# Last layer of a four-layer kernel: turned projections of queries and keys, and another order of its attention

### What does this kernel compute?

```python
def _rope(x):                      # pairs of neighbours within a head
    x0, x1 = (x[..., 0::2], x[..., 1::2])
    o0 = x0 * cos - x1 * sin
    o1 = x1 * cos + x0 * sin
    return jnp.stack([o0, o1], axis=-1).reshape(x.shape)

def _mha(x, w_qkv, b_qkv, w_ao, b_ao, n_head):      # n_head 16, hd 8
    ...
    qkv = x @ w_qkv + b_qkv
    q, k, v = jnp.split(qkv, 3, axis=-1)
    q = _rope(q.reshape(B, T, n_head, hd)).transpose(0, 2, 1, 3)
    k = _rope(k.reshape(B, T, n_head, hd)).transpose(0, 2, 1, 3)
    v = v.reshape(B, T, n_head, hd).transpose(0, 2, 1, 3)
    attn = jnp.einsum('bhqd,bhkd->bhqk', q, k) * (1.0 / np.sqrt(hd))
    attn = jax.nn.softmax(attn, axis=-1)
    out = jnp.einsum('bhqk,bhkd->bhqd', attn, v)
    ...
```

### Which lines change?

Queries and keys of layer 3 are projected with features on partitions, twice: with the weights' columns in lane order, and with the two of each pair exchanged. The rotation is then a multiply of each by a table (cosine, signed sine) that has features on partitions too, and an add. ScalarE makes the reordered weights and biases and the widened tables in layer 2; TensorE turns the tables there, and computes the keys' bias. ScalarE masks the queries. In the attention nine heads' first scores stand ahead of the second pass instead of eight, banks and places are dealt anew, the first value group is split around the last turn of the maxima, the last value group comes ahead of the turning of the results, and one division serves all sixteen heads. The diff, cut:

```diff
+            # tensor, layer 2, behind the input products of the scan
+            eng.wait_ge(sem("wide3"), 2)
+            for b in range(G):
+                claim(eng, TABLE_BANK[b], "tab3", b + 1)
+                for j in range(2):
+                    for wt in range(NB):
+                        last = pe.transpose(bank(TABLE_BANK[b])[:, tile_cols(j * NB + wt)], wide3[:, j, b * NB + wt, :], ident)
+                last.then_inc(sem("tab3_mm"), 1)
...
             modulations_of_time()
-            keep_warm(0, 6)
+            eng.wait_ge(sem("qk3_w"), 6)
+            claim(eng, BIAS3_BANK, "kb3", 1)
+            for v in range(2):
+                last = mm(bank(BIAS3_BANK)[:, v:v + 1], bqk3[:, v, 1, :], row0[:, 0:1])
+            last.then_inc(sem("kb3_mm"), 1)
+            keep_warm(2, 5)
...
-            eng.wait_ge(sem("ld_w3"), 16)
-            qk_biases(3, 0)
-            norm_turn(4, 0)
-            keep_warm(3, 4)
-            queries_and_keys(3, 0)
-            values(3, 0)
-            norm_turn(4, 1)
-            qk_biases(3, 1)
-            queries_and_keys(3, 1)
-            l3_qkT(0)
-            values(3, 1)
-            keep_warm(6, 3)
-            l3_qkT(1)
-            keep_warm(0, 2)
+            def l3_query_biases():
+                claim(eng, Q3_BANK, "rope_t3", 1)
+                for v in range(2):
+                    mm(bank(Q3_BANK)[:, tile_cols(v)], bqk3[:, v, 0, :], row0[:, :], v == 0, False)
+            def l3_queries():
+                eng.wait_ge(sem("hT"), G * 4 + 1)
+                for v in range(2):
+                    last = mm(bank(Q3_BANK)[:, tile_cols(v)], wqk3[:, v, 0, :], hT[:, 0:P], False, v == 1)
+                last.then_inc(sem("q3_mm"), 1)
+            def l3_all_keys(b):
+                eng.wait_ge(sem("hT"), G * 4 + b + 1)
+                for v in range(2):
+                    claim(eng, K3_BANK[b][v], "rope_t3", 2 + 2 * b + v)
+                    mm(bank(K3_BANK[b][v])[:, 0:TG], wqk3[:, v, 1, :], hT[:, half(b)]).then_inc(sem("k3_mm"), 1)
+            eng.wait_ge(sem("qk3_w"), 6)
+            l3_query_biases()
+            norm_turn(4, 0)
+            keep_warm(5, 3)
+            l3_queries()
+            norm_turn(4, 1)
+            l3_all_keys(0)
+            l3_all_keys(1)
+            values(3, 0)
+            values(3, 1)
+            keep_warm(5, 2)
...
-            for h in range(4, 8):
+            for h in range(4, 7):
                 l3_first((h,))
-                zeros_beside(h)
+                zeros_beside(((h + 2) % G3, (h + 3) % G3), (4 + (h + 2) % G3, 4 + (h + 3) % G3))
             eng.wait_ge(sem("consts3"), 3)
             l3_turn_max(0)
-            keep_warm(5, 2)
-            l3_keys((0, 1), (8, 9))
-            l3_keys((2, 3), (10, 11), 1)
-            l3_keys((4, 5), (12, 13))
-            l3_keys((6, 7), (14, 15))
-            l3_turn_max(2)
+            l3_first((7, 8))
+            zeros_beside((1, 2), (5, 6))
+            l3_keys((0, 1), (9, 10))
+            l3_keys((2, 3), (11, 12), 1)
+            l3_keys((4, 5), (13, 14))
+            l3_keys((6, 7), (15,), 2)
+            l3_keys((8, 9, 10, 11))
...
-            l3_values(0)
-            l3_keys((8, 9, 10, 11))
+            l3_values(0, range(2))
             l3_turn_max(3)
+            l3_values(0, range(2, NT))
+            l3_keys((12, 13, 14, 15))
             l3_values(1)
-            l3_keys((12, 13, 14, 15))
             l3_values(2)
+            l3_values(3)
             l3_tokens(False)
-            l3_values(3)
             l3_tokens(True)
             keep_warm(5, 3)
...
+            # scalar, layer 2 (norm_evac(2, 0) and (2, 1) stood together before)
+            norm_evac(2, 0)
+            eng.wait_ge(sem("ld_w3"), 16)
+            for j, name in enumerate(("cos3", "sin3")):
+                act.copy(wide3[:, j, :, :].rearrange("p w (g d e) -> p w g d e", g=G3, e=G3),
+                         W(name)[:, D3:].rearrange("p (w d) -> p w d", d=D3).unsqueeze(2).unsqueeze(4).to_broadcast([P, NT, G3, D3, G3]))                   .then_inc(sem("wide3"), 1)
+            norm_evac(2, 1)
+            for o, i in ((wqk3, W("wqkv3")[:, 0:2 * P]), (bqk3, W("rqkv3"))):
+                act.copy(o[:, 0, :, :]..., i...).then_inc(sem("qk3_w"), 1)
+                for n in range(2):
+                    act.copy(o[:, 1, :, :]...[:, n], i...[:, 1 - n]).then_inc(sem("qk3_w"), 1)
+            for b in range(G):
+                eng.wait_ge(sem("tab3_mm"), b + 1)
+                act.copy(tab3[:, b, :, :].rearrange("p j q -> p (j q)"), bank(TABLE_BANK[b])).then_inc(sem("tab3"), 1)
+            eng.wait_ge(sem("kb3_mm"), 1)
+            act.copy(kb3[:, :], bank(BIAS3_BANK)[:, 0:2]).then_inc(sem("kb3"), 1)
...
+            # scalar, layer 3, behind norm_evac(4, 1); the copies of kT3 are gone
+            eng.wait_ge(sem("q3"), 1)
+            for e in range(G3):
+                act.activation(qm3[:, e, :], q3[:, :], ACT.Copy, scale=lane3[:, e:e + 1]).then_inc(sem("qm3"), 1)
+            values_evac(3, 0)
+            values_evac(3, 1)
...
+            # vector, layer 3, in place of l3_rope_parts, l3_rope and the masking
             def l3_queries():
+                tt(qab3[:, :, :], bank(Q3_BANK)[:, 0:2 * P]..., tab3[:, 0, :, 0:P], ALU.mult).then_inc(sem("rope_t3"), 1)
+                tt(q3[:, :], qab3[:, 0, :], qab3[:, 1, :], ALU.add).then_inc(sem("q3"), 1)
+            def l3_all_keys(b):
+                for v in range(2):
+                    eng.wait_ge(sem("k3_mm"), 2 * b + v + 1)
+                    stt(kab3[:, b, v, :], bank(K3_BANK[b][v])[:, 0:TG], kb3[:, v:v + 1], tab3[:, b, v, :], ALU.add, ALU.mult)\
+                        .then_inc(sem("rope_t3"), 1)
+                eng.wait_ge(sem("rope_t3"), 5 if b else 3)
+                tt(kT3[:, half(b)], kab3[:, b, 0, :], kab3[:, b, 1, :], ALU.add).then_inc(sem("kT3"), 1)
```

More of the change, by code:

```diff
@@ L188, in build_program @@
         window[1] = 0
-        qk3, ra3, rb3 = (carve(window, [P, S3, P]) for n in range(3))
         p3 = carve(window, [P, NP3, NT, P])
+        wide3 = carve(window, [P, 2, NT, P])
         v3 = carve(early, [P, NT, H3, PAD])
@@ L198, in build_program @@
         gT3, sg3 = carve(early, [P, 4, P]), carve(early, [P, 4, P])
+        tab3 = carve(early, [P, G, 2, TG])
+        wqk3, bqk3 = (carve(early, [P, 2, 2, P]) for n in range(2))
+        qab3, kab3 = carve(early, [P, 2, P]), carve(early, [P, G, 2, TG])
+        q3, kb3 = carve(early, [P, P]), carve(early, [P, 2])
         kT3 = kT1
@@ L210, in build_program, with qk_pieces @@
         QK_BANK, V_BANK = (6, 0), (7, 1)
[L212 to L219, removed]
+        def qk_pieces(b):
+            return [(b * NB + wt, slice(wt * 2 * P, (wt + 1) * 2 * P), slice(0, 2 * P)) for wt in range(NB)]
         def turned1(w, j):
@@ L255, in turned_max3 @@
             return bank(TURN3[e])[:, 3 * P:3 * P + P // 2].bitcast(BF16)
[L257 to L263, removed]
+        ST3_HEADS = (3, 0, 1, 2, 7, 4, 5, 6, 8, 9, 10, 11, 12, 13, 14, 15)
+        ST3_BANK = (7, 4, 5, 6, 7, 4, 5, 6, 7, 4, 0, 1, 6, 3, 2, 7)
+        TURN3 = (4, 7, 0, 2)
+        VALUE3 = (5, 5, 5, 1)
+        TOKEN3, OT3_BANK = 0, 3
+        Q3_BANK, K3_BANK, V3_BANK, TABLE_BANK, BIAS3_BANK = 2, ((6, 3), (0, 1)), 7, (0, 4), 5
         QH_BANK = (2, 3, 6, 7)
@@ L528, in l1_qkT, with qk_bias, qk_biases, queries_and_keys @@
                     last.then_inc(sem("qkT_mm"), 1)
-            def qk_bias(layer, b, wt):
+            def qk_bias(b, wt):
                 if wt == 0:
[L533 to L537, removed]
+                    claim(eng, QK_BANK[b], "rope_t", 3 * (b + 1))
+                i, cols, of = qk_pieces(b)[wt]
+                mm(bank(QK_BANK[b])[:, cols], row0[:, :], W("rqkv1")[:, of], i == b * NB, False)
+            def qk_biases(b):
                 for wt in range(NB):
[L540 to L545, removed]
+                    qk_bias(b, wt)
+            def queries_and_keys(b):
+                eng.wait_ge(sem("hT"), b + 1)
+                for i, cols, of in qk_pieces(b):
+                    last = mm(bank(QK_BANK[b])[:, cols], hT[:, tile_cols(i)], W("wqkv1")[:, of], False, i % NB == NB - 1)
                 last.then_inc(sem("qk_mm"), 1)
@@ L549, in values @@
                 m = G if layer == 3 else 0
-                claim(eng, V_BANK[b], "vv", m + b + 1)
+                k, at = (V3_BANK, NB * b) if layer == 3 else (V_BANK[b], 0)
+                if layer == 1 or b == 0:
+                    claim(eng, k, "vv", m + (b + 1 if layer == 1 else G))
                 for wt in range(NB):
-                    last = mm(bank(V_BANK[b])[:, tile_cols(wt)], hT[:, tile_cols(b * NB + wt)], W(f"wqkv{layer}")[:, 2 * P:3 * P])
+                    last = mm(bank(k)[:, tile_cols(at + wt)], hT[:, tile_cols(b * NB + wt)], W(f"wqkv{layer}")[:, 2 * P:3 * P])
                 last.then_inc(sem("v_mm"), 1)
@@ L557, in _ @@
             eng.wait_ge(sem("row0"), 2)
-            qk_bias(1, 0, 0)
```

(103 more changed lines are left out.)

13 lines of the change are left out of this document (removed).

### What did one profiled run look like?

One profiled execution on the slowest core, in us unless ns is written; L12 is line 12 of the kernel. 1 busy time (PEld: TensorE's weight loads), 2 busy tenths in 40 slices (PEclk: granted clock), 3 DMA queues, 4 the chain that ended last, 5 costly groups with the idle time before them and its releaser, 6 DMA issues.

```text
span 129.3 us, 2726 instructions; the slowest of 8 cores (128.2 to 129.3 us)
## 1 busy us (share of the span) xinstructions
PE 119.3 (92%) x1008; PEld 85.1 (66%) x1008; DVE 89.4 (69%) x249; ACT 60.8 (47%) x126; POOL 39.4 (31%) x77
## 2 busy tenths in 40 slices
PE   6999999998989799999998998899899999987892
PEld 2148889997656356658895575489674577764381
DVE  0368799987988999955988699643595968414322
ACT  4227224654885768656741200282136047486150
POOL 1052456942025799504703101340300111100110
PEclk9999999999999999999999999999999999999999
DMA  3999999800000000000000000000000000000000
GB/s 81 235 226 341 310 257 351 322 27 0 0 8 0 0 0 0 0 5 0 3 0 0 8 0 0 0 0 0 0 5 0 0 5 0 5 0 5 0 0 20
DMA packets 2536, 7.15 MB, mean 55 GB/s; under 512 B 236, under 2 KB 1500, under 8 KB 2268
## 3 DMA queue, kind: packets, MB, share of 16 engines
q1 hardware_dynamic: 2380, 6.72, 17.2%
q10 hardware_dynamic: 144, 0.27, 0.8%
HBM read 6.92 MB, written 0.07 MB: 54 GB/s over the span
## 4 chain that ended last, share of the span: by engine, by line
PE 77%; DVE 13%; issue 3%; ACT 3%; POOL 1%; POOLq 0%; DVEq 0%
PE pp L307 65%; DVE window L1199 3%; DVE early L1199 3%; PE pp L590 3%; PE pp L386 2%; PE pp L481 2%; DVE early L1574 1%; DVE xn L1205 1%; POOL rstd L1041 1%; ACT early L931 1%; PE pp L610 1%; PE pp L527 1%; DVE squares L1432 1%; PE pp L690 1%; DVE X L1208 1%
## 5 line engine op out<-in xcount | busy, mean ns | idle before, releaser
L307 PE MATMUL pp<-zeros 128*128 128x512 bf16 (+1 forms) x88 | 22.8, 404 | 1.5 <-POOL zeros L1043 1.0
L1041 POOL TENSOR_TENSOR rstd<-var,mhalf 128x2 f32<-128x2 f32 (+1 forms) x11 | 7.7, 703 | 46.1 <-DVE var L1205 46.1
L854 ACT ACTIVATE hT<-pp,shf,scl 128x256 f32<-128x256 f32 (+1 forms) x11 | 6.1, 553 | 22.9 <-PE pp L481 22.9
L307 PEld LDWEIGHTS pp<-zeros 128*128 128x128 bf16 (+1 forms) x88 | 8.2, 102 | 8.5 <-issue 2.8
L1636 DVE TENSOR_REDUCE nm<-pp 128x1 f32<-128x512 f32 x16 | 10.1, 684 | 3.0 <-PE pp L307 3.0
L307 PE MATMUL pp<-hT,w_sb 128*128 128x256 f32 (+1 forms) x48 | 10.7, 355 | 0.1
L1019 ACT ACTIVATE window<-pp 128x512 f32<-128x512 f32 x16 | 8.5, 598 | 4.7 <-PE pp L307 4.7
L920 ACT ACTIVATE gT<-pp,w_sb 128x256 f32<-128x256 f32 x16 | 7.2, 474 | 4.1 <-PE pp L307 4.1
L307 PE MATMUL pp<-kT,early 32*128 32x128 f32 (+1 forms) x80 | 8.9, 355 | 0.1
L307 PEld LDWEIGHTS pp<-hT,w_sb 128*128 128x128 f32 x48 | 7.3, 190 | 1.7 <-ACT hT L854 1.1
L307 PE MATMUL pp<-early,qT 128*128 128x512 f32 x16 | 7.7, 602 | 0.7 <-ACT early L931 0.7
(11 more groups left out here) (230 smaller groups left out, 260.6 us busy)
## 6 DMA issues: line engine op xcount, KB each, us to landing
wm_sb<-wm SPq DMA_DIRECT2D x1, 1290.0 KB, 10.0
w_sb<-w SPq DMA_DIRECT2D x1, 1078.5 KB, 18.1
rw_sb<-rows SPq DMA_DIRECT2D x1, 832.0 KB, 13.2
w_sb<-w SPq DMA_DIRECT2D x1, 790.5 KB, 14.4
early<-adj SPq DMA_DIRECT2D x2, 384.0 KB
w_sb<-w SPq DMA_DIRECT2D x1, 706.0 KB, 19.1
w_sb<-w SPq DMA_DIRECT2D x1, 311.0 KB, 5.0
xT<-xt ACTq DMA_DIRECT2D x1, 266.0 KB, 4.0
```

Of the source, the lines that this page charges most:

```text
L307: return pe.matmul(o, l, r, start=start, stop=stop)
L854: return act.activation(o, i, ACT.Identity, bias=bias, scale=scale)
L1041: return pool.tensor_tensor(o, a, b, op)
```

### What were the times without the change?

| | |
|---|---|
| time, median of 3 runs | 131.45 us (131.32 to 131.86) |
| the profiled execution's own time | 131.09 us |
| span of its slowest core | 129.3 us |
| spans of the 8 cores | 128.2 to 129.3 us |
| PE (TensorE products) busy | 119.3 us, 92% |
| DVE (VectorE) busy | 89.4 us, 69% |
| ACT (ScalarE) busy | 60.8 us, 47% |
| POOL (GpSimd) busy | 39.4 us, 31% |
| chain that ended last | PE 77%, DVE 13%, issue 3%, ACT 3% |
| granted TensorE clock | 0.998 to 1.0 of full speed on all cores |

### What was expected?

The last layer was taken as bound by one chain through TensorE, with no engine full. Terms of -1.5, -1.4 and +0.3 us summed to -2.6 us, giving 128.9 us, range 127.9 to 130.4 us.

### Faster or slower?

Faster: a run takes 1.1% less time than it did.

| | before | after |
|---|---|---|
| median of 16 runs | 131.46 us | 130.11 us |
| ratio, 95% interval | | 0.9892 (0.9863 to 0.9921) |
| span of the slowest core | 129.3 us (core 0) | 129.3 us (core 2) |
| spans of the 8 cores | 128.2 to 129.3 us | 127.0 to 129.3 us |
| PE, DVE, ACT, POOL busy | 119.3, 89.4, 60.8, 39.4 us | 119.4, 89.2, 66.2, 38.3 us |

The kernel is 1.35 us faster by the medians; 128.9 us had been forecast.

A forecast was written before the change was run, and what follows sets the result against it.

The forecast's parts named there:

- The preparation: Layer 3 before the first score: projections come out turned, turns and copies go, first score about 1.5 us earlier.
- The attention: End of layer 3's attention: last values no longer wait, one division costs 0.2 us, small gaps close; together about 1.4 us gained.
- the step that failed: Attention's end: last values follow at once and hide the copy, instead of waiting 1.2 us for copy and turns.
- small gaps: Layer 3's attention: scores one head ahead and values around the maximum's turn close further gaps, 0.4 us by estimate.
- The scores one head ahead: Layer 3's attention: claimed to close small gaps, within the 0.4 us estimated together with values around the maximum's turn.
- The one division: Attention's end: one division over all heads instead of a short last one costs 0.2 us back.
- Layer 2, forecast +0.3 us: Layer 2 on TensorE: table turns and two bias products, about 1 us, partly replace zero products; 0.3 us added.
- The fear that the table copies on ScalarE would hold back the scan: Layer 2 rival: slow table expansions and masks on ScalarE eat the whole gain, 131.8 us; chance of slower 0.04.

### Why was the prediction right in its direction and twice too large in its gain?

The main cause of the gain is that two things of the last layer start earlier: the first score, by 1.06 us, because queries and keys come out of the projection already turned, so that no turn and no copy follow and VectorE masks nothing; and the last exponentials, which end 1.09 us sooner behind the first score (17.45 us instead of 18.54), mostly because the last four keys now stand ahead of the values on TensorE. What follows the exponentials gives 0.42 us of that back. Layer 2 pays 0.36 us for it. Together that is 1.38 us by the traces, and the kernel went from 131.46 to 130.11 us. With the new projection alone it took 130.66 us where the kernel before took 131.31 us in the same runs, with the new attention alone 130.45 us.

**The preparation, forecast -1.5 us, measured -1.06 us.** The mechanism held: VectorE set the first score, and its eight operations took about the time read for them (0.42, 0.29, 0.88 for two, 0.42, 0.87 for two, and 0.42 us). The second hT came 0.33 us earlier, where 0.4 us had been named, and the first score came another 0.73 us sooner behind it. The term was too large because the operations were added up without what stands between them: VectorE idled 0.26 us for the keys' first product, and the first score followed the last add by 0.11 us. Set beside the kernel before by the same add to X, VectorE was done at 97.15 us and not at the 96.8 us of the prediction.

**The attention, forecast -1.4 us, measured -0.67 us. This is the step that failed.** The prediction said that the last values, freed from the copy and turns of 1.2 us, would follow at once. They did not: TensorE stopped in the same place for the last exponentials. The row that shows it was there before the change: four exponentials from 114.90 for 2.07 us, so that the last ended at 116.97, while the last values started at 117.12 anyhow. The 1.2 us lay in the shadow of a second wait as long. With only this part added to the new projection (last values ahead of the turns, one division) the stretch from the common first instruction to the last add grew from 60.73 to 60.83 us: TensorE stood 1.21 us for the exponentials, and the longer division was all that changed the sum. With the last four exponentials halved in the whole new kernel the stop vanished on seven of eight cores and the stretch fell by 0.94 us, from 60.04 to 59.10.

**What the attention did gain came mostly from a line that the prediction did not name.** Its small gaps, 0.4 us, were the scores one head ahead and the values around the turn of a maximum. The last four keys now stand ahead of the second group's values, so their exponentials start earlier. With that line put back the exponentials ended 0.77 us later, the stretch grew by 0.62 us, and the kernel lost nearly half of its whole gain (ratio to before 0.9941 instead of 0.9892). The split of the first values around the turn and the new banks were not tried by themselves. A TensorE with its program in order has to be given the work that feeds another engine first, and the work that nobody waits for last. The Trainium skill, page "TensorE: Matmul & The Clock Gate", section "Step-by-step: what each phase is for", states that products stay in program order and only weight loads are pulled ahead. The trace agrees: with only the attention's end added to the new projection TensorE stood from 115.44 to 116.65 us for the last values, though the copy that three of the four turns behind them need ended at 116.06.

**The scores one head ahead** were taken to help a little. With eight heads first instead of nine the stretch was 60.06 us against 60.04 us. The head ahead brings the exponentials' end 0.33 us forward, and 0.31 us are lost again behind them, where the last values start 0.43 to 0.46 us after the last exponential instead of 0.15. That late start does not belong to the order alone: with three products with zeros fewer in layer 2 and the same attention the values started after 0.14 us and paused behind the third recorded product instead, to the same end. And with the last exponentials halved one core of eight paused 0.34 us ahead of the last group of values, though its exponentials had long ended. A pause of about 0.3 us thus goes with the place of the instructions in TensorE's program and comes on some cores without a wait; what makes it is open.

**The one division, forecast +0.2 us, measured +0.12 us** (1.18 to 1.30 us from the last values' end to the result).

**Layer 2, forecast +0.3 us, measured +0.36 us.** Right in cause and size: eight turns and two bias products stand ahead of the scan's output products, and five products with zeros behind them filled TensorE until 0.65 us past the moment at which the scan's first output was ready. With two of them instead of five the stretch was 13.43 us, as in the kernel before. The fear that the table copies on ScalarE would hold back the scan did not come true: they took 1.12 us, in what had been 1.5 us of idle time, and the second hT of layer 2 came when it had before.

The forecast of 128.9 us missed 130.11 by 1.2 us, and 130.11 lies inside 127.9 to 130.4 only near its edge. That it does is partly luck, since the line that saved the attention's gain was not in the sum.

### What carries over to other kernels?

Before a wait is counted as gained, look up when every other input of the instruction behind it arrives: here one row of ScalarE, which ends 0.15 us before the product that was to move up, would have taken the whole 1.2 us from the forecast. When new work goes ahead of a place where an engine is kept busy with filler, take the filler out by the time of the new work. On an engine that runs in order, put what feeds the slowest consumer ahead of what only has to be done by the end.

### What did the runs show of the hardware?

- TensorE paused for about 0.3 us near one place of its program, the last values of the attention, in some kernels and on some cores. In the kernel after the change the first weight load came 0.11 us behind the last exponential and the first product only 0.43 to 0.46 us behind it. With eight heads' first scores ahead instead of nine, and banks without a wait, the product came after 0.14 to 0.15 us. With three products with zeros fewer in layer 2 it came after 0.14 to 0.15 us too, but the pause followed behind the third recorded product and ended at the same 0.42 to 0.46 us. The kernel with the values ahead of the last keys showed a start with the pause and one without it on different cores of one execution (60.8 us on four cores, 60.5 us on four). With the last exponentials halved one core paused 0.34 us there with nothing left to wait for. The cause is open.
- The time of a core before layer 2 differed more than the change is worth: the first operation on `bbar` started between 64.81 and 67.07 us on the eight cores after the change, while the stretch behind it agreed within 0.18 us.
